# Attention with softmax on eight cores: keys projected one pair ahead, score halves adjacent at first, extra matmuls in the head, pair 0 moved by DMA, x rounded on VectorE, a tail with two sets of banks

## The chip, the cores and the metric

One Trainium2 chip, all 8 cores. Each core takes 4,096 of the 32,768 tokens and runs the same program on its own; no core waits for another. The metric is device microseconds of the slowest core. Engines of a core: PE (TensorE), DVE (VectorE), ACT (ScalarE), POOL (GpSimd), SP (SyncE, which here only issues DMAs); PEld is PE's weight load.

## What is computed

```python
# B, N, D = 512, 64, 128; H, ATT = 8, 32; fp32 in and out
Q, K, V = (jnp.einsum('bnd,hdk->bhnk', x, W) for W in (W_Q, W_K, W_V))
attn = softmax(jnp.einsum('bhnk,bhmk->bhnm', Q, K) * ATT ** -0.5)
ctx = jnp.einsum('bhnm,bhmk->bhnk', attn, V)          # heads side by side: H * ATT = 256
y = relu(ctx + x @ W_res)
```

## The kernel before

A core's tokens are cut into 16 pairs of 256 tokens (a pair is two tiles of 128 tokens, or four items of the batch). x and the weights are split into a rounded part (`x_hi`, `w_hi`) and the rest (`x_lo`, `w_lo`), and a projection is three matmuls into the same bank (`three_products`, L283). The stages of a pair q, which the texts below write with a letter:

- K(q) and Q(q): keys and queries, 6 matmuls of 256 columns each, into `kq_banks` (pair 1 into `vr_banks`); ACT copies them to `kT` and `qT` (`copy_keys` L440, `copy_queries` L444).
- S(q): scores, 64 small matmuls in two halves (`first_scores`, `second_scores`, L320) into `score_banks`. The second half waits for the first (`half_scored`).
- DVE: the row maxima (L553), the subtraction (`shift`, L564), and a transposition by 32x32 blocks (`turn_blocks`, L579). ACT takes the exponential (L472); then 16 DMAs for each two pairs, 10 issued by SP and 6 by POOL, bring the blocks to their partitions (`move_blocks`, L176). Pairs 0, 14 and 15 do without DVE's blocks and the DMAs: PE transposes them by an identity matrix (T(q), `transpose`, L366), and ACT takes the exponential from the bank (L478).
- V(q): values and residual, 6 matmuls of 512 columns into `vr_banks`; ACT copies them to `v_blocks` and `res_sb` (`copy_vr`, L461 and L463).
- A(q): 64 small matmuls (`attend`, L383) give the context and, by a column of ones, the sums. DVE takes reciprocals and scales (`context`, L584 and L590), POOL adds the residual (L252), ACT does relu (`finish`, L487), and SP stores four tiles at a time.

The order is written out by hand: each engine runs `step(s)` for s = 0 to 16, and the tables `VR_PAIRS`, `CTX_PAIRS` and `COPY_VR` say which pairs a step takes. In the middle PE's step s is A(s-5), first half of S(s), K(s+2), second half of S(s), Q(s+2), V(s-2). Ahead of step 0 PE runs 7 matmuls on zeros (`WARM_UPS`, L428), K(0) and Q(0); step 0 holds S(0), K(1), Q(1), K(2), Q(2). ACT rounds x for pair s+4 in step s (`round_x`, L448), POOL takes the rest (`rest_x`, L236), and K waits for that (`x_split`). In the tail the last V's go to `kq_banks` or `vr_banks` in turn, A(14) uses `vr_banks`, and DVE adds the residual of the last two pairs (L609, L614); `add_before_last` first waits until a buffer of `out_sb` has been stored, as there are two of them.

Every wait is a semaphore count, and each engine runs its instructions in order.

## Time and profile before

| | us |
|---|---|
| median of 3 runs of the kernel before (114.34 to 116.56) | 115.72 |
| the profiled execution, device time | 116.54 |
| its span, first to last instruction, slowest core (core 0) | 114.7 |
| spans of the 8 cores | 110.2 to 114.7 |
| busy on core 0: PE, DVE, ACT, POOL | 100.7, 74.1, 81.0, 58.1 |

The profile is of one execution, which took 116.54 us; its slowest core spans 114.7, so 1.84 lie outside the span. PE is busy for 88% of it. A busy time is an average over head, middle and tail, which have different limits, so the rows further down are taken stage by stage.

### The profile page before, as it was taken

How to read it: one execution, taken by the hardware profiler on the slowest of the kernel's cores; microseconds unless marked ns; L12 is line 12 of the kernel's file. 1: busy time of each engine (PE TensorE's matmuls, PEld its weight loads, DVE VectorE, ACT ScalarE, POOL GpSimd, SP SyncE). 2: the span in 40 equal slices, each digit the busy share in tenths (PEclk: the TensorE clock that was granted, in tenths of full speed). 3: DMA queues.
4: the chain of work that ended last, by engine and by line, in shares of the span. 5: the costliest groups of instructions: out<-in, count | busy, mean ns of one | idle time of the engine just before them, and what ended most of it. 6: DMA issues, size and time to landing. Idle time of an engine off the chain costs nothing.

```text
span 114.7 us, 5316 instructions; the slowest of 8 cores (110.2 to 114.7 us)
## 1 busy us (share of the span) xinstructions
PE 100.7 (88%) x2367; PEld 83.1 (72%) x2367; DVE 74.1 (65%) x88; ACT 81.0 (71%) x164; POOL 58.1 (51%) x94
## 2 busy tenths in 40 slices
PE   5697995998989999999999999999999799869700
PEld 2186994976968888888878788888797577667600
DVE  0650800848595969697877879696969483851670
ACT  4104243495989887988979797979797895929722
POOL 7904834039222970977097529743940594044400
PEclk9999999589999999999999999999999999999996
DMA  1879600002210742272727264535553565242755
GB/s 54 227 142 244 253 0 0 0 6 78 76 34 0 209 118 54 50 212 72 234 76 221 49 218 113 163 96 185 155 139 79 197 177 152 49 133 55 189 183 183
DMA packets 10135, 13.98 MB, mean 122 GB/s; under 512 B 2080, under 2 KB 7008, under 8 KB 9984
## 3 DMA queue, kind: packets, MB, share of 16 engines
q1 hardware_dynamic: 8480, 10.82, 32.3%
q0 software_dynamic: 1344, 2.56, 8.4%
q8 instruction: 18, 0.29, 1.2%
q10 hardware_dynamic: 288, 0.26, 0.7%
q14 instruction: 5, 0.04, 0.1%
HBM read 2.62 MB, written 4.19 MB: 59 GB/s over the span
## 4 chain that ended last, share of the span: by engine, by line
PE 73%; DVE 9%; DMA 6%; ACT 6%; issue 3%; POOL 1%; DVEq 0%; ACTq 0%
PE kq_banks L283 26%; PE score_banks L320 18%; PE vr_banks L283 17%; PE ctx_banks L383 10%; DMA out<-out_sb 4%; DVE row_max L553 3%; DMA w_in<-w_t 3%; DVE shifted L564 2%; PE ctx_banks L366 2%; ACT v_blocks L461 1%; ACT qT L444 1%; DVE w_hi L536 1%; ACT probs_t L478 1%; ACT out_sb L487 1%; ACT out_sb L494 1%
## 5 line engine op out<-in xcount | busy, mean ns | idle before, releaser
L553 DVE TENSOR_REDUCE row_max<-score_banks 128x16 f32<-128x1024 f32 x16 | 19.6, 1224 | 26.1 <-PE score_banks L320 26.1
L252 POOL TENSOR_TENSOR out_sb<-res_sb,context_sb 128x512 f32<-128x512 f32 x14 | 18.0, 1287 | 29.6 <-DVE context_sb L590 27.5
L461 ACT ACTIVATE v_blocks<-vr_banks 64x256 f32<-64x256 f32 x56 | 21.5, 384 | 9.6 <-PE vr_banks L283 9.1
L320 PE MATMUL score_banks<-kT,qT 32*64 32x64 f32 x1024 | 23.1, 229 | 1.6 <-DVE shifted L564 0.8
L176 POOL DMA_DIRECT2D probs_t<-probs x42 | 20.9, 503 | 5.7 <-ACT probs L472 5.7
L320 PEld LDWEIGHTS score_banks<-kT,qT 32*64 32x64 f32 x1024 | 18.7, 138 | 6.9 <-issue 2.1
L283 PE MATMUL kq_banks<-x_hi,w_lo 128*128 128x256 f32 x60 | 21.1, 351 | 2.4 <-POOL x_lo L236 1.2
L383 PEld LDWEIGHTS ctx_banks<-v_blocks,probs_t 128*32 128x32 f32 x960 | 14.6, 110 | 6.1 <-issue 6.0
L383 PE MATMUL ctx_banks<-v_blocks,probs_t 128*32 128x66 f32 x960 | 17.0, 222 | 1.5 <-DVE context_sb L590 1.5
L283 PE MATMUL kq_banks<-x_lo,w_hi 128*128 128x256 f32 x60 | 18.3, 306 | 0.0
L283 PE MATMUL kq_banks<-x_hi,w_hi 128*128 128x256 f32 x60 | 18.1, 302 | 0.0
L236 POOL TENSOR_TENSOR x_lo<-x_in,x_hi 128x256 fp32r<-128x256 f32 x15 | 11.0, 737 | 13.4 <-ACT x_hi L448 13.3
L579 DVE STREAM_TRANSPOSE turned<-shifted 128x1024 f32<-128x1024 f32 x13 | 16.2, 1245 | 0.4
L283 PEld LDWEIGHTS kq_banks<-x_hi,w_lo 128*128 128x128 f32 x60 | 12.7, 211 | 5.1 <-DVE w_lo L538 2.0
L564 DVE TENSOR_TENSOR shifted<-score_banks,row_max 128x1024 f32<-128x1024 f32 x13 | 15.9, 1224 | 0.4
L472 ACT ACTIVATE probs<-turned 128x1024 f32<-128x1024 f32 x13 | 13.6, 1050 | 0.0
L283 PEld LDWEIGHTS kq_banks<-x_lo,w_hi 128*128 128x128 f32 x60 | 12.7, 211 | 0.1
L283 PEld LDWEIGHTS kq_banks<-x_hi,w_hi 128*128 128x128 f32 x60 | 12.7, 212 | 0.0
L444 ACT ACTIVATE qT<-kq_banks 128x512 f32<-128x512 f32 x15 | 9.0, 597 | 4.8 <-PE kq_banks L283 4.8
L283 PE MATMUL vr_banks<-w_lo,x_hi 128*128 128x512 f32 x28 | 11.2, 401 | 0.6 <-ACT res_sb L463 0.6
L283 PE MATMUL vr_banks<-w_hi,x_lo 128*128 128x512 f32 x28 | 11.0, 393 | 0.0
L283 PE MATMUL vr_banks<-w_hi,x_hi 128*128 128x512 f32 x28 | 10.9, 390 | 0.0
(61 smaller groups left out, 121.5 us busy)
## 6 DMA issues: line engine op xcount, KB each, us to landing
probs_t<-probs SPq DMA_DIRECT2D x60, 64.0 KB, 2.5
out<-out_sb SPq DMA_DIRECT2D x7, 512.0 KB, 3.6
probs_t<-probs POOLq DMA_DIRECT2D x36, 64.0 KB
x_in<-x_t SPq DMA_DIRECT2D x1, 1024.0 KB, 11.2
x_in<-x_t SPq DMA_DIRECT2D x1, 512.0 KB, 9.2
probs_t<-probs SPq DMA_DIRECT2D x10, 32.0 KB, 2.1
w_in<-w_t SPq DMA_DIRECT2D x2, 128.0 KB, 3.5
x_in<-x_t SPq DMA_DIRECT2D x1, 256.0 KB, 4.6
```

What stands on the lines that cost most here:

```text
L176: eng.dma_start(probs_t[g % P_RING][to:to + BLOCK, n, u, :, :].rearrange("p u hp k -> p (u hp k)"), probs[g % 2][BLOCK * n:BLOCK * n + BLO ...
L236: nc.gpsimd.tensor_tensor(x_lo[:, c], x_in[:, c], x_hi[:, c].bitcast(fp32), ALU.subtract).then_inc(x_split, 1)
L252: nc.gpsimd.tensor_tensor(out_sb[i][:, u, :], res_sb[q % R_RING][:, :, :], context_sb[q % C_RING][:, :, :], ALU.add).then_inc(added, 1)
L283: last = nc.tensor.matmul(psum, stationary, moving, start=(n == 0), stop=(n == 2))
L320: last = nc.tensor.matmul(score[j][N * b:N * b + N, u, 2 * c + i, :], qT[q % 2][rows, c, tok], kT[q % 2][rows, c, tok], start=True, stop=True)
L383: last = nc.tensor.matmul(ctx_of(q)[BLOCK * n:BLOCK * n + BLOCK, u].rearrange("p (j hp) e -> p j hp e", j=2)[:, :, hp, :], probs_t[q // 2 ...
L444: nc.scalar.activation(qT[q % 2][:, :, :], query_psum(q), ACT.Copy).then_inc(queries_copied, 1)
L461: nc.scalar.activation(v_blocks[q % V_RING][64 * j:64 * j + 64, :, b, :, j, 0:ATT], v[:, :, j, :, :], ACT.Copy)
L472: nc.scalar.activation(probs[q // 2 % 2][:, :, u, :].rearrange("p c u k -> p c (u k)"), turned[q % 2][:, :, :], ACT.Exp, scale=SCALE).then ...
L553: nc.vector.tensor_reduce(out=row_max[q % 2][:, :], in_=score_banks[:, :].rearrange("p (h k) -> p h k", k=N), axis=AX.X, op=ALU.max).then_ ...
L564: last = nc.vector.tensor_tensor(shifted[q % 2][:, :].rearrange("p (kh h k) -> p h kh k", kh=2, h=2 * H), score_banks[:, :].rearrange("p ( ...
L579: nc.vector.transpose(turned[q % 2][:, :, :].rearrange("p c q -> p (c q)"), shifted[q % 2][:, :]).then_inc(turns_made, 1)
```

## The change

Step s of PE now projects K(s+1) and Q(s+1), where it was K(s+2) and Q(s+2), and V(s-1), where it was V(s-2). In steps 0 to 4 both halves of S(s) follow each other, ahead of K. Matmuls on zeros stand at five places of the head, 18 in all (`keep_busy`), where there were 7 at one place. Pair 0 goes the way of pairs 1 to 13 (DVE's blocks and DMAs), so T(0) is gone and the first group of moves has full size. x of pairs 4 to 15 is rounded on DVE at the end of steps 0 to 11, and POOL's rest waits for that. Rings of `v_blocks` and `res_sb` have 4 buffers (5 before), `out_sb` 3 (2 before). In the tail all V's stay in `vr_banks`, V(15) stands ahead of T(15), the last four A's follow one another on `kq_banks` and `ctx_banks` in turn, POOL adds the residual of pair 14, and DVE ends pair 15 one tile after the other.

```diff
-    DMA_PAIRS = range(1, PAIRS - 2)
-    VR_PAIRS = {q + 2: [q] for q in range(PAIRS - 4)}
...
+    DMA_PAIRS = range(PAIRS - 2)
+    LAG = 5
+    CTX_PAIRS = {q + LAG: [q] for q in range(PAIRS - 6)}
     CTX_PAIRS.update({LAST: [LAST - 5, LAST - 4], LAST + 1: [LAST - 3, LAST - 2, LAST - 1, LAST]})
...
-    V_RING, R_RING, C_RING, P_RING = 5, 5, 4, 3
+    V_RING, R_RING, C_RING, P_RING, O_RING = 4, 4, 4, 3, 3
...
         def ctx_of(q):
-            banks = vr_banks if q == LAST - 1 else ctx_banks
+            banks = kq_banks if q in (LAST - 3, LAST - 1) else ctx_banks
...
         @block.sync
...
-            store(TILES - 4, 2, last_finished, 1)
-            store(TILES - 2, 1, last_finished, 2)
+            store(TILES - 4, 2, finished, LAST)
+            store(TILES - 2, 1, last_finished, 1)
...
         @block.gpsimd
...
             def rest_x(q):
-                pool.wait_ge(x_rounded, q + 1)
+                if q < 4:
+                    pool.wait_ge(x_rounded, q + 1)
+                else:
+                    pool.wait_ge(more_x_rounded, q - 3)
...
-                    if q < LAST - 1:
+                    if q < LAST:
                         add_residual(q)
...
             set_zeros()
             rest_x(1)
-            set_ones()
             rest_x(2)
             split_vr_weights()
+            set_ones()
             rest_x(3)
...
         @block.tensor
...
+            def keep_busy(n):
+
+                for _ in range(n):
+                    nc.tensor.matmul(ctx_banks[:, 0:512], zeros[:, 0:128], zeros[:, :], start=True, stop=True)
+
             def step(s):
-                if s < LAST:
-                    for q in CTX_PAIRS.get(s, []):
-                        attend(q)
+                if s < LAG:
+
                     first_scores(s)
-                    if s == LAST - 1:
-                        project_vr(LAST - 3)
-                    elif s > 0:
-                        project_keys(s + 2)
                     second_scores(s)
-                    if s == 1:
-                        transpose(0)
                     if s == 0:
-                        for q in (1, 2):
-                            project_keys(q)
-                            project_queries(q)
-                    elif s == LAST - 1:
-                        project_vr(LAST - 2)
+                        keep_busy(3)
+                    project_keys(s + 1)
+                    project_queries(s + 1)
+                    if s == 0:
+                        keep_busy(3)
                     else:
-                        project_queries(s + 2)
-                        for q in VR_PAIRS.get(s, []):
-                            project_vr(q)
+                        project_vr(s - 1)
+                elif s < LAST:
+                    attend(s - LAG)
+                    first_scores(s)
+                    project_keys(s + 1)
+                    second_scores(s)
+                    project_queries(s + 1)
+                    project_vr(s - 1)
                 elif s == LAST:
                     attend(LAST - 5)
                     first_scores(s)
                     project_vr(LAST - 1)
+                    attend(LAST - 4)
                     second_scores(s)
-                    attend(LAST - 4)
                     transpose(LAST - 1)
                 else:
-                    attend(LAST - 3)
+                    project_vr(LAST)
                     transpose(LAST)
-                    project_vr(LAST)
-                    for q in (LAST - 2, LAST - 1, LAST):
+                    for q in (LAST - 3, LAST - 2, LAST - 1, LAST):
                         attend(q)
...
-            for _ in range(WARM_UPS):
-                nc.tensor.matmul(vr_banks[:, 0:512], zeros[:, 0:128], zeros[:, :], start=True, stop=True)
+            keep_busy(8)
             project_keys(0)
+            keep_busy(2)
             project_queries(0)
+            keep_busy(2)
...
         @block.scalar
...
             def step(s):
-                for q in COPY_VR.get(s, []):
-                    copy_vr(q)
+                if s >= 2:
+                    copy_vr(s - 2)
+                if s == LAST:
+                    for q in CTX_PAIRS[s - 1]:
+                        finish(q)
+                    copy_vr(LAST - 1)
                 if s - 1 in DMA_PAIRS:
                     exp(s - 1)
...
-                if s + 4 < PAIRS:
-                    round_x(s + 4)
-                if 1 <= s < LAST - 1:
-                    copy_keys(s + 2)
-                    copy_queries(s + 2)
+                if 1 <= s < LAST:
+                    copy_keys(s + 1)
+                    copy_queries(s + 1)
...
+            finish(LAST - 5)
             copy_vr(LAST)
-            finish(LAST - 3)
-            finish(LAST - 2)
-            for u in range(3):
+            exp_turned_by_pe(LAST)
+            for q in (LAST - 4, LAST - 3, LAST - 2, LAST - 1):
+                finish(q)
+            for u in range(2):
                 finish_last(u)
...
         @block.vector
...
+            def round_x(q):
+                dve.wait_ge(x_loaded[x_load_of(q)], 16)
+                nc.vector.tensor_copy(x_hi[:, columns(q)], x_in[:, columns(q)]).then_inc(more_x_rounded, 1)
...
+                if s + 4 < PAIRS:
+                    round_x(s + 4)
...
-            add_before_last()
-            invert_sums(LAST)
             for u in range(2):
+                invert_last(u)
                 scale_last(u)
-            for u in range(2):
                 add_last(u)
```

What stands on PE at step 1, before (`score_banks` are the scores of pair 1, `kq_banks` the keys of pair 3, the last row T(0)):

```order
L320 MATMUL score_banks<-kT1,qT1 64x64 x16
L283 MATMUL kq_banks<-x_hi,w_lo 128x256
L283 MATMUL kq_banks<-x_lo,w_hi 128x256
L283 MATMUL kq_banks<-x_hi,w_hi 128x256
L283 MATMUL kq_banks<-x_hi,w_lo 128x256
L283 MATMUL kq_banks<-x_lo,w_hi 128x256
L283 MATMUL kq_banks<-x_hi,w_hi 128x256
L320 MATMUL score_banks<-kT1,qT1 64x64 x16
L366 MATMUL ctx_banks<-identity,shifted0 128x128 x8
```

And in the changed kernel (the first row is the end of Q(1), `zeros` are the fillers, the `kq_banks` rows are K(2)):

```order
L280 MATMUL vr_banks<-x_hi,w_hi 128x256
L386 MATMUL ctx_banks<-zeros 128x512 x3
L317 MATMUL score_banks<-kT1,qT1 64x64 x32
L280 MATMUL kq_banks<-x_hi,w_lo 128x256
L280 MATMUL kq_banks<-x_lo,w_hi 128x256
L280 MATMUL kq_banks<-x_hi,w_hi 128x256
```

Both halves of S(1) now stand together ahead of the keys, T(0) is gone, and three fillers stand where S(1) has to wait.

What stands on DVE in steps 4 and 5, before (maximum, shift and turn of pairs 3 and 4, then the context of pair 0):

```order
L553 TENSOR_REDUCE row_max1<-score_banks 128x16 [waits scored]
L564 TENSOR_TENSOR shifted1<-score_banks,row_max1 128x16x2x32 [waits maxed]
L579 STREAM_TRANSPOSE turned1<-shifted1 128x1024 [waits exped,scores_shifted]
L553 TENSOR_REDUCE row_max0<-score_banks 128x16 [waits scored]
L564 TENSOR_TENSOR shifted0<-score_banks,row_max0 128x16x2x32 [waits maxed]
L579 STREAM_TRANSPOSE turned0<-shifted0 128x1024 [waits exped,scores_shifted]
L584 RECIPROCAL inv_sum0<-ctx_banks 128x16 [waits attended]
L590 TENSOR_TENSOR context_sb0<-ctx_banks,inv_sum0 128x512 [waits inverted]
```

And in the changed kernel, from step 4 on (the CAST rounds x of pair 8):

```order
L552 TENSOR_REDUCE row_max0<-score_banks 128x16 [waits scored]
L561 TENSOR_TENSOR shifted0<-score_banks,row_max0 128x16x2x32 [waits maxed]
L576 STREAM_TRANSPOSE turned0<-shifted0 128x1024 [waits exped,scores_shifted]
L615 CAST x_hi<-x_in 128x256 [waits x_loaded4]
L581 RECIPROCAL inv_sum0<-ctx_banks 128x16 [waits attended]
L587 TENSOR_TENSOR context_sb0<-ctx_banks,inv_sum0 128x512 [waits inverted]
L552 TENSOR_REDUCE row_max1<-score_banks 128x16 [waits scored]
L561 TENSOR_TENSOR shifted1<-score_banks,row_max1 128x16x2x32 [waits maxed]
```

A CAST has come between the turn of a pair and the context of the pair five back.

The end of PE's program before, from T(14) on (`kq_banks<-w_lo` and so on is V(15); the `v_blocks` rows are A(12) to A(15)):

```order
L366 MATMUL kq_banks<-identity,shifted0 128x128 x8
L383 MATMUL ctx_banks<-v_blocks2,probs_t0 32x2x33 x32
L366 MATMUL score_banks<-identity,shifted1 128x128 x8
L283 MATMUL kq_banks<-w_lo,x_hi 128x512
L283 MATMUL kq_banks<-w_hi,x_lo 128x512
L283 MATMUL kq_banks<-w_hi,x_hi 128x512
L283 MATMUL kq_banks<-w_lo,x_hi 128x512
L283 MATMUL kq_banks<-w_hi,x_lo 128x512
L283 MATMUL kq_banks<-w_hi,x_hi 128x512
L383 MATMUL ctx_banks<-v_blocks3,probs_t0 32x2x33 x32
L383 MATMUL vr_banks<-v_blocks4,probs_t1 32x2x33 x32
L383 MATMUL ctx_banks<-v_blocks0,probs_t1 32x2x33 x32
```

And in the changed kernel (V(15) is in `vr_banks`):

```order
L356 MATMUL kq_banks<-identity,shifted0 128x128 x8
L280 MATMUL vr_banks<-w_lo,x_hi 128x512
L280 MATMUL vr_banks<-w_hi,x_lo 128x512
L280 MATMUL vr_banks<-w_hi,x_hi 128x512
L280 MATMUL vr_banks<-w_lo,x_hi 128x512
L280 MATMUL vr_banks<-w_hi,x_lo 128x512
L280 MATMUL vr_banks<-w_hi,x_hi 128x512
L356 MATMUL score_banks<-identity,shifted1 128x128 x8
L376 MATMUL kq_banks<-v_blocks0,probs_t0 32x2x33 x32
L376 MATMUL ctx_banks<-v_blocks1,probs_t0 32x2x33 x32
L376 MATMUL kq_banks<-v_blocks2,probs_t1 32x2x33 x32
L376 MATMUL ctx_banks<-v_blocks3,probs_t1 32x2x33 x32
```

V(15) has moved ahead of T(15), and the four A's stand together.

## Rows read from the trace of the kernel before

**Rows 1.** All cores: span, and mean granted TensorE clock.

```profile
core 0: 114.7 us, clock 0.975
...
core 2: 110.2 us, clock 0.985
...
core 4: 113.3 us, clock 0.989
```

**Rows 2.** Core 0, chain of waits: start us, us, what, matmuls.

```profile
5.55 3.07 PE kq_banks L283 x12
...
20.45 1.90 PE ctx_banks L366 x8
...
38.10 1.07 PE ctx_banks L383 x64
...
39.79 0.91 PE kq_banks L283 x6
...
42.23 1.37 PE vr_banks L283 x6
...
43.60 1.07 PE ctx_banks L383 x64
...
111.70 0.75 ACT out_sb L494 x2
```

**Rows 3.** Core 0, timeline: start us, us, engine, line, operation, count [idle before].

```profile
0.81 5.14 POOL L223 MEMSET v_blocks<- 128x1056 f32 x5 [0.29 <-POOLq L665]
...
1.26 3.17 PE L428 MATMUL vr_banks<-zeros 128*128 128x512 bf16 x7 [1.26 <-DVE zeros L632]
...
3.97 1.07 DVE L536 CAST w_hi<-w_in 128x256 fp32r<-128x256 f32 x1 [2.76 <-DMA w_in<-w_t]
...
5.75 0.35 DVE L536 CAST w_hi<-w_in 128x256 fp32r<-128x256 f32 x1
...
9.29 2.35 PE L320 MATMUL score_banks<-kT,qT 32*64 32x64 f32 x64 [0.69 <-ACT qT L444]
```

**Rows 4.** Core 2, timeline of the head.

```profile
7.24 1.48 PE L320 MATMUL score_banks<-kT,qT 32*64 32x64 f32 x64 [0.69 <-ACT qT L444]
...
10.86 0.42 ACT L448 ACTIVATE x_hi<-x_in 128x256 fp32r<-128x256 f32 x1 [3.37 <-DMA x_in<-x_t]
```

**Rows 5.** Core 0, windows: us; PE, PEld, DVE, ACT, POOL busy; clock, DMA, GB/s.

```profile
20.40:22.00 1.60, 1.60 (x13) 1.60 (x9) 1.47 (x2) 0.47 (x1) 0.00 (x0) 0.50 0.00 0
```

**Rows 6.** Core 0, costliest groups: count | busy, mean ns | idle before.

```profile
L252 POOL TENSOR_TENSOR out_sb<-res_sb,context_sb 128x512 f32<-128x512 f32 x14 | 18.0, 1287 | 29.6 <-DVE context_sb L590 27.5
...
L461 ACT ACTIVATE v_blocks<-vr_banks 64x256 f32<-64x256 f32 x56 | 21.5, 384 | 9.6 <-PE vr_banks L283 9.1
...
L579 DVE STREAM_TRANSPOSE turned<-shifted 128x1024 f32<-128x1024 f32 x13 | 16.2, 1245 | 0.4
...
L472 ACT ACTIVATE probs<-turned 128x1024 f32<-128x1024 f32 x13 | 13.6, 1050 | 0.0
...
L444 ACT ACTIVATE qT<-kq_banks 128x512 f32<-128x512 f32 x15 | 9.0, 597 | 4.8 <-PE kq_banks L283 4.8
```

**Rows 7.** Core 0, timeline of a late step and the tail.

```profile
85.43 1.22 DVE L553 TENSOR_REDUCE row_max<-score_banks 128x16 f32<-128x1024 f32 x1 [0.87 <-PE score_banks L320]
...
90.84 7.80 SPq L176 DMA_DIRECT2D probs_t<-probs  x10
...
107.37 1.14 PE L383 MATMUL ctx_banks<-v_blocks,probs_t 128*32 128x66 f32 x64
...
108.43 0.63 ACT L487 ACTIVATE out_sb<-out_sb 128x512 f32<-128x512 f32 x1 [0.60 <-POOL out_sb L252]
...
109.69 0.69 DVE L609 TENSOR_TENSOR out_sb<-res_sb,context_sb 128x512 f32<-128x512 f32 x1 [1.14 <-DMA out<-out_sb]
```

**Rows 8.** Core 4, chain of waits, its last piece.

```profile
108.66 0.75 ACT out_sb L494 x2
```

**Rows 9.** Core 0, DMA issues: count, KB each, median us to landing.

```profile
probs_t<-probs SPq DMA_DIRECT2D x60, 64.0 KB, 2.5
```

More of the change, by code:

```diff
@@ L82, in build_attention_program @@
         context_sb = [sb(f"context_sb{i}", [128, 2, F]) for i in range(C_RING)]
-        out_sb = [sb(f"out_sb{i}", [128, GT, F]) for i in range(2)]
+        out_sb = [sb(f"out_sb{i}", [128, GT, F]) for i in range(O_RING)]
         identity = sb("identity", [128, 128])
@@ L96, in build_attention_program @@
         x_loaded = [sem(f"x_loaded{i}") for i in range(len(X_LOADS))]
-        stored = [sem(f"stored{i}") for i in range(2)]
+        stored = [sem(f"stored{i}") for i in range(O_RING)]
         zeros_set = sem("zeros_set")
@@ L169, in move_blocks @@
         def move_blocks(eng, g, blocks, done):
-            u = slice(GT // 2 if g == 0 else 0, GT)
             for i in blocks:
@@ L204, in _ @@
                 step(s)
-            store(TILES - 4, 2, last_finished, 1)
-            store(TILES - 2, 1, last_finished, 2)
+            store(TILES - 4, 2, finished, LAST)
+            store(TILES - 2, 1, last_finished, 1)
             groups = TILES // GT
-            sp.wait_ge(stored[0], 16 * (groups // 2))
-            sp.wait_ge(stored[1], 16 * (groups // 2 + 2))
+            for i in range(O_RING):
+                stores = len(range(i, groups, O_RING)) + (2 if (groups - 1) % O_RING == i else 0)
+                sp.wait_ge(stored[i], 16 * stores)
         @block.gpsimd
@@ L516, in _ @@
             round_x(2)
[L517 to L519 removed]
+            copy_keys(1)
+            copy_queries(1)
             round_x(3)
[L521 removed]
+            for s in range(PAIRS):
                 step(s)
+            finish(LAST - 5)
             copy_vr(LAST)
[L524 to L526 removed]
+            exp_turned_by_pe(LAST)
+            for q in (LAST - 4, LAST - 3, LAST - 2, LAST - 1):
+                finish(q)
+            for u in range(2):
                 finish_last(u)
[L528 to L529 removed]
+            act.wait_ge(last_finished, 2)
+            act.dma_start(out[(TILES - 1) * TILE:, :],
+                          out_sb[LAST // 2 % O_RING][:, GT - 1, :]).then_inc(stored[LAST // 2 % O_RING], 16)
         @block.vector
@@ L559, in shift @@
                 dve.wait_ge(maxed, q + 1)
-                if q >= 2 and q - 2 not in DMA_PAIRS:
-                    dve.wait_ge(transposed, turned_by_pe(q - 2))
                 if q in DMA_PAIRS:
@@ L621, in step @@
             def step(s):
-                now = CTX_PAIRS.get(s, [])
-                if now:
-                    context(now[0])
+                for q in CTX_PAIRS.get(s, []):
+                    context(q)
                 maxima(s)
@@ L628, in step @@
                     turn_blocks(s)
-                for q in now[1:]:
-                    context(q)
+                if s + 4 < PAIRS:
+                    round_x(s + 4)
             nc.vector.memset(zeros[:, :], 0.0).then_inc(zeros_set, 1)
```

83 lines of the change are left out of this document (32 added, 51 removed).

## Prediction

> **What bounds the kernel now.** I read the cores first. The slowest spans 114.7 us, the fastest 110.2 [rows 1], and the program and the amount of data are the same, so 4.5 us hang on something that differs by core. The chain of waits of core 0 shows where to look: from A(0) at 38.10 to A(1) at 43.60 a step takes 5.50 and is PE from end to end (A 1.07, K 0.91, V 1.37 and so on) [rows 2]. That middle is a PE limit which this change leaves as it is. What can move is the head, up to A(0), and the tail.
>
> The head shows the difference between cores. On core 0 the 12 matmuls of K(0) and Q(0) take 3.07, where 6 take 0.91 later [rows 2], and S(0) takes 2.35, where core 2 needs 1.48 [rows 3, 4]. PE of core 0 thus begins at the lower of its two levels (1.2 GHz); core 2 has the upper one (2.4 GHz) at 7.24 already. The granted clock of core 0 is also 0.50 in 20.40 to 22.00, where T(0) took 1.90 for 8 matmuls [rows 2, 5]. Ahead of its slow start PE did 7 matmuls on zeros until 4.43 and then waited until 5.55 for the split weights [rows 2, 3]; there is also a wait ahead of S(0), 0.69 [rows 3].
>
> In the tail A(15) ends at 107.37 + 1.14 = 108.5 [rows 7], 6.2 ahead of the span's end, and DVE sat 1.14 of that waiting for a store [rows 7]. The last ACT work ends at 111.70 + 0.75 = 112.45; the last store takes the remaining 2.25 [rows 1, 2].
>
> **The head, worked out for core 0.** One more filler ahead of K(0) ends before 5.55: 7 took 3.17, so one is about 0.43 at the lower level [rows 3], and it costs nothing. K(0), two fillers and Q(0) then take 3.07 + 0.86 = 3.93, until 9.48; the copy of the queries takes 0.60 [rows 6] and S(0) starts near 10.15, 0.86 later than the 9.29 of before. That is the price of the fillers. What they buy: PE works from 5.55 to 9.9 without a gap, and core 2, whose S(0) came out fast, tells me that the upper level can be there by then. For S(0) I take the middle of 2.35 and 1.48, 1.9, until 12.05. Three fillers at the upper level are 0.65, K(1) and Q(1) 1.82, until 14.5; the copy of the queries makes it 15.3 with its handing over, under cover of three more fillers. DVE's maximum and shift of pair 0, two operations of about 1.22 [rows 7], are done by then, as is x of pair 1, which POOL must split.
>
> Steps 1 to 4: S 1.48 (the halves now wait for each other with nothing between, as in core 2's S(0)), K and Q 1.82, V 1.37, in all 4.67 of PE. The chain over DVE, S to maximum to shift to the next S, is 1.48 + 1.22 + 1.22 + some 0.2 = 4.1, so it no longer sets the step. DVE's own load is two of 1.22, the turn 1.25 [rows 6] and the new CAST 0.35 [rows 3], 4.05. ACT's is four copies of 0.384 and one of about 0.6, so 2.15, with the exponential 1.05 and two copies of 0.60: 4.4 [rows 6]. All fit, but closely. A(0) starts at 15.3 + 4 x 4.67 = 34.0, against 38.10: **-4.1**. In this T(0) is gone with its 1.90 at the lower level, and pair 2's projections have left step 0; nothing of it is left to add.
>
> Bounds. With the upper level from K(0) on, S(0) starts at 8.7, S(1) at 13.4 and A(0) at 32.1 (-6.0). With the lower level until Q(1) ends, S(0) ends at 12.5, the fillers at 13.8, Q(1) at 16.9, S(1) starts at 17.5 and A(0) at 36.2 (-1.9). I take the value between, as PE then has no gap over 0.3 from 5.55 to the end of step 0, where both cores shown have 0.69 ahead of S(0) [rows 3, 4].
>
> Covers to check: moves of the full first group. The exponential of pair 1 follows the copies of V(0): 20.0 + 2.15 + 1.05 = 23.2; 10 issues on SP take 7.8 [rows 7], and the last, issued 0.8 before that ends, lands 2.5 later [rows 9], at 32.7. A(0) at 34.0 has 1.3 to spare, and an earlier head brings both earlier. POOL's ones and identity move behind the V weights; their first reader is now the copy of V(0) at 20. Rounding of x on DVE is three steps ahead of its K. Core 2's x for pairs 2 and 3 lands at 10.86 [rows 4], and ACT takes that rounding ahead of the copies of K(1) and Q(1): S(1) there starts no earlier than about 12.5. Cores that are quick today therefore gain less than core 0.
>
> **The middle.** Steps 5 to 14 keep their matmuls: 5.50 each. DVE waits 0.87 for S late in the middle [rows 7]. The CAST of 0.35 [rows 3] takes 0.35 of that; ACT loses a rounding. Cost 0, while the CAST waits for nothing. Rings of 4 hold, since A(s-5) and its residual are done a step ahead of the copy that reuses the buffer.
>
> **The tail.** From the start of A(9), before: 38.10 + 9 x 5.50 = 87.6 to 108.5, 20.9. After, counted from A(10), one step of 5.50 later: A and half of S 1.75, V(14) starts at 2.25 when the copies of V(13) are done (2.15), ends 3.65, A(11) 4.7, S(15) 5.4. T(14) and V(15) fill PE to 7.9. DVE does the context of pair 11 (0.95, an estimate from the 0.69 of a 512-column operation [rows 7] and a reciprocal), maximum and shift until 8.35. T(15) ends at 9.45. The four A's take 1.1, and the last two wait for a context each, so A(15) ends near 14.0. Sum 19.5: **-1.4**. Bounds: 0, if the copies of ACT are late at every V, and -2.0, if no wait is left. A(12) needs the moves of pairs 12 and 13: exponential at step 14 + 3.2, 7.8 of issues, landing 1.7 after, so 12.7 after the start of A(9); A(12) starts at 5.5 + 9.45 = 14.95. Covered by 2.
>
> From the end of A(15): POOL adds pairs 12, 13 and 14 one after the other at 1.29 each [rows 6], from 0.95 after the end of A(12), 3.4 ahead; so it ends 1.5 after A(15). Then relu of pair 14 0.63 [rows 7], the two last relus 0.75, the store 2.25 [rows 1, 2]: 5.15, against 6.2: **-1.0**. The wait for a store (1.14) is gone with the third buffer; POOL's add is what is late next. Bounds: -1.8, if POOL's add is not late (DVE's own chain ends 0.8 sooner), and +0.6, if the stores pile up (below).
>
> Sum: 116.54 - 4.1 - 1.4 - 1.0 = 110.0. The profiled execution is 0.8 above the median of 115.72, as the second slowest of four figures, so a median of the changed kernel may lie a little under its own sum; I forecast **109.8 us**.
>
> **Rivals.** (1) Stores end last. Everything after the exponential of pair 15 on ACT now comes within 7 us: two groups of 512 KB, then 512 KB more. For it: core 4 ended its ACT work at 109.41 [rows 8], yet spans 113.3 [rows 1], 3.9 later instead of 2.25, so a tail can be held up by 1.65. Against it: core 0 was not. 110.0 + 1.65 = 111.7.
>
> (2) The fillers don't bring the upper level in time on the slowest core: the upper bound of the head, 2.2 more, 112.2. For it: 7 fillers and 12 projections did not do it on core 0. Against: both had gaps beside them.
>
> (3) All cores get the upper level early: the lower bound of the head, 1.9 less, 108.1. For it: core 2 has it with 7 fillers.
>
> (4) Slower: DVE's CAST and POOL get in each other's way. A CAST of the same form took 1.07 beside POOL's memsets and 0.35 as they ended [rows 3]. If each of 12 CASTs waits for an add of 1.29, DVE's step is 4.05 + 0.95 + 1.29 = 6.3 against 5.50, so 0.8 in each of steps 5 to 11, 5.6, and in steps 0 to 3 (4.05 + 1.29 = 5.3 against 4.67) 0.65 each, 2.6: 118.2. It decides once a CAST waits more than the 0.5 that is left of the 0.87. Against it: at the CAST POOL has nothing to do but issue DMAs, as its rest of x waits for this very CAST and its add for the context that stands behind the CAST on DVE. The Trainium skill's page "SBUF — State Buffer", section "Who interferes with whom", says that a copy or cast of VectorE in a two-port mode and an instruction of GpSimd hold a shared pair of ports in turn, each for its whole length, and that GpSimd's writing of DMA descriptors is held up the same way. The trace agrees for the memsets, with 1.07 against 0.35; by that rule the 6 issues of POOL in even steps could be late by a CAST each, 0.35, which the covers above hold.
>
> (5) The change doesn't do what it says: the level stays low through steps 0 and 1 whatever PE is fed. Then the head gains about nothing, and the tail's 2.4 is left: 114.1.
>
> **How the numbers follow.** Forecast 0.52 (its own range 108.5 to 111.2), rival 1 0.16, rival 2 0.12, rival 3 0.11, rival 4 0.05, rival 5 0.04. A measurement of this kernel tells about 2% from no change, 2.3 us, so faster means under 113.4. The first four are: 0.91, of which I leave 0.04 for two prices at once. The same: rival 5 and that, 0.08. Slower: rival 4, 0.05. The range reaches from below rival 3 to above rival 2, 107.2 to 113.0.
>
> **What would show it.** Right: S(0) of the slowest core near 10 and between 1.5 and 2.3 long, no 0.50 of the granted clock after 12; S(n) to S(n+1) 4.6 to 4.8 in steps 1 to 4; A(0) near 34, A's 5.50 apart; the four last A's within 4.6; the end about 5.2 after A(15), with relu of pair 14 waiting for POOL. Wrong: steps of more than 5.6 in the middle with DVE in front of the scores (rival 4); ACT in front of each S in steps 1 to 4; A(0) or A(12) waiting for moves; a last store that lands 3 or more after its issue (rival 1).

## The result, and the profile after

| us | before | after |
|---|---|---|
| median of 4 runs each | 115.69 | 110.50 |
| lowest to highest | 114.34 to 116.56 | 108.94 to 110.67 |
| the profiled execution | 116.54 | 110.56 |
| its slowest core's span | 114.7 (core 0) | 108.8 (core 3) |

The ratio after to before is 0.956, with a 95% interval of 0.947 to 0.964: faster, by 5.2 us in the median. The forecast was 109.8, from 107.2 to 113.0. The profiled execution took 110.56 where the sum said 110.0; but all three terms of that sum are off, and the errors nearly cancel. (Medians here are over all runs; ratios leave out runs in which one die was slowed or which took over 1.5% more than the fastest of their kernel, so a few rest on fewer runs.) Cores first (span, mean granted clock):

```profile
core 3: 108.8 us, clock 0.986
...
core 6: 108.5 us, clock 0.984
```

The other six lie between 106.3 and 108.1, those of before between 110.2 and 113.3 [rows 1]. Cores 3 and 6 start slowly, as cores 0, 3 and 6 did before. The chain of waits of core 3 (start us, us, what, matmuls) shows the head:

```profile
5.55 1.77 PE kq_banks L280 x6
...
9.48 0.85 PE ctx_banks L386 x2
10.34 0.67 PE score_banks L317 x32
...
11.05 0.69 PE score_banks L317 x32
11.74 0.75 PE ctx_banks L386 x3
12.50 1.43 PE vr_banks L280 x12
...
16.09 1.62 PE kq_banks L280 x12
17.71 1.39 PE vr_banks L280 x6
19.09 0.67 PE score_banks L317 x32
...
32.34 1.07 PE ctx_banks L376 x64
```

Against [rows 2, 3]: K(0), fillers and Q(0) run at the lower pace until 10.3, as forecast, but S(0) then takes 0.67 + 0.04 + 0.69 = 1.40, where before took 2.35, and all that follows runs at the upper pace. The fillers of 512 columns show it too: 0.43 each at 9.48, 0.25 each at 11.74. A step is S 1.40, K and Q 1.62 and V 1.39, 4.41, and A(0) starts at 32.3 instead of 38.1. The stretch of steps 1 to 4 has no lower level in it on any of the eight cores; that of core 3 (us; PE, PEld, DVE, ACT, POOL busy; clock, DMA, GB/s):

```profile
12.40:32.20 19.80, 19.43 (x344) 15.89 (x342) 17.63 (x19) 15.91 (x30) 10.46 (x25) 1.00 0.22 66
```

This answers to [rows 5], where core 0 had 0.50. In the middle A(0) to A(9) take 49.55 on core 3, as on core 0 before. (On core 7 they take 50.47, of which 0.72 is a wait of the kind told of in the last section.) The CAST that came onto DVE, one row of the view of its line (duration min, median, max in ns), and who waited for it:

```profile
L615 DVE CAST x_hi<-x_in x12: 249/252/255, 15.5 to 72.4; 128x256 fp32r<-128x256 f32 x12
...
  POOL x_lo L232: 19.9, 9
```

All twelve took 0.25, less than the 0.35 of [rows 3], so none was held up by POOL. POOL waited for them, 19.9 in all, with nothing else to do. The tail is where the forecast fails. The chain of core 3 again:

```profile
99.51 1.13 PE kq_banks L376 x64
100.64 0.93 PE ctx_banks L376 x63
101.57 3.17 issue
104.73 0.26 PE ctx_banks L376
...
106.18 0.42 ACT out_sb L488
```

63 of the 64 matmuls of A(15) are done by 101.57, the last one starts at 104.73, and in between PE waits for nothing that the profile shows. All eight cores have this gap, 2.3 to 3.2 long. From the start of A(9) to the end of A(15) it is thus 105.0 - 81.9 = 23.1, where before had 20.9 and the forecast 19.5; from there to the end of the span 3.8, where before had 6.2 and the forecast 5.15, since POOL's additions and most stores were done while PE stood.

What does PE wait for? The page's part on DMA queues (packets, MB, share of 16 engines) has a queue of code:

```profile
q8 instruction: 18, 0.29, 1.1%
```

0.29 MB in 18 packets is 16 KB each. On core 3 the last two packets land at 97.93 and 103.22, and PE goes on 1.5 us after each, with A(14) at 99.51 and with the last matmul at 104.73. Counted in order of their start, the wait ahead of A(14) is PE's record 4540 and the weight load of the last matmul is record 4796 of 4799: 256 records apart, so both can be the first of a piece. (On a few cores one record is missing and the count is one lower.) There are 18 such edges, 256 apart, from record 444 to record 4796, as many as there are packets; and in all fourteen profiles of this document no record behind an edge starts less than 1.1 us after its packet has landed. The kernel before has 4795 records in all, so its last matmul stood in front of that edge. The Trainium skill's page "Advanced Engine Details and Errata", section "ISA Cache", says the same of the size: a line is 16 KB, 256 instructions. The experiments test whether this is the cause.

### The profile page after: what moved, and what is told of

It reads as the page before. It is cut to its first block, busy times and chain, and to the rows that moved or that the text cites. A ratio compares the mean times of both kernels' runs of the same rounds, so it can differ in the third digit from the quotient of the medians.

```text
span 108.8 us, 5320 instructions; the slowest of 8 cores (106.3 to 108.8 us)
## 1 busy us (share of the span) xinstructions
PE 97.8 (90%) x2370; PEld 78.7 (72%) x2370; DVE 78.1 (72%) x101; ACT 77.7 (71%) x151; POOL 58.1 (53%) x92
## 4 chain that ended last, share of the span: by engine, by line
PE 82%; DVE 6%; issue 4%; DMA 3%; ACT 2%
PE kq_banks L280 25%; PE vr_banks L280 21%; PE score_banks L317 18%; PE ctx_banks L376 12%; PE ctx_banks L386 3%; DMA w_in<-w_t 3%; PE kq_banks L376 2%; ACT v_blocks L457 1%; DVE context_sb L587 1%; DVE shifted L567 1%; DVE w_hi L535 1%; DVE row_max L552 1%; PE score_banks L356 1%; ACT res_sb L459 1%; DVE inv_sum L581 0%
## 5 line engine op out<-in xcount | busy, mean ns | idle before, releaser
L457 ACT ACTIVATE v_blocks<-vr_banks 64x256 f32<-64x256 f32 x64 | 24.5, 383 | 11.6 <-PE vr_banks L280 11.0
L552 DVE TENSOR_REDUCE row_max<-score_banks 128x16 f32<-128x1024 f32 x16 | 19.6, 1224 | 13.2 <-PE score_banks L317 13.2
L249 POOL TENSOR_TENSOR out_sb<-res_sb,context_sb 128x512 f32<-128x512 f32 x15 | 19.2, 1285 | 14.6 <-DVE context_sb L587 14.3
L232 POOL TENSOR_TENSOR x_lo<-x_in,x_hi 128x256 fp32r<-128x256 f32 x15 | 11.0, 736 | 25.6 <-DVE x_hi L615 19.9
L167 POOL DMA_DIRECT2D probs_t<-probs x42 | 20.9, 505 | 3.3 <-ACT probs L468 3.3
L317 PE MATMUL score_banks<-kT,qT 32*64 32x64 f32 x1024 | 22.2, 223 | 0.5
L317 PEld LDWEIGHTS score_banks<-kT,qT 32*64 32x64 f32 x1024 | 17.8, 132 | 6.0 <-ACT qT L440 2.0
L576 DVE STREAM_TRANSPOSE turned<-shifted 128x1024 f32<-128x1024 f32 x14 | 17.4, 1246 | 0.5
L280 PE MATMUL kq_banks<-x_lo,w_hi 128*128 128x256 f32 x60 | 17.6, 292 | 0.0
L561 DVE TENSOR_TENSOR shifted<-score_banks,row_max 128x1024 f32<-128x1024 f32 x14 | 17.1, 1224 | 0.5
L468 ACT ACTIVATE probs<-turned 128x1024 f32<-128x1024 f32 x14 | 14.7, 1050 | 0.7 <-DVE turned L576 0.7
L280 PE MATMUL vr_banks<-w_lo,x_hi 128*128 128x512 f32 x32 | 12.8, 401 | 0.6 <-ACT res_sb L459 0.6
L280 PE MATMUL vr_banks<-w_hi,x_lo 128*128 128x512 f32 x32 | 12.6, 394 | 0.0
L280 PE MATMUL vr_banks<-w_hi,x_hi 128*128 128x512 f32 x32 | 12.5, 390 | 0.0
```

What stands on the lines that cost most here:

```text
L167: eng.dma_start(probs_t[g % P_RING][to:to + BLOCK, n, :, :, :].rearrange("p u hp k -> p (u hp k)"), probs[g % 2][BLOCK * n:BLOCK * n + BLO ...
L232: nc.gpsimd.tensor_tensor(x_lo[:, c], x_in[:, c], x_hi[:, c].bitcast(fp32), ALU.subtract).then_inc(x_split, 1)
L249: nc.gpsimd.tensor_tensor(out_sb[i][:, u, :], res_sb[q % R_RING][:, :, :], context_sb[q % C_RING][:, :, :], ALU.add).then_inc(added, 1)
L280: last = nc.tensor.matmul(psum, stationary, moving, start=(n == 0), stop=(n == 2))
L317: last = nc.tensor.matmul(score[j][N * b:N * b + N, u, 2 * c + i, :], qT[q % 2][rows, c, tok], kT[q % 2][rows, c, tok], start=True, stop=True)
L457: nc.scalar.activation(v_blocks[q % V_RING][64 * j:64 * j + 64, :, b, :, j, 0:ATT], v[:, :, j, :, :], ACT.Copy)
```

## Experiments

The runs below share a chip and the runs of the kernel before in groups of four, so ratios are compared, and stages of cores whose heads are alike.

**One filler less.** The changed kernel with PE's code one weight load and one matmul shorter:

```diff
                     project_queries(s + 1)
                     if s == 0:
-                        keep_busy(3)
+                        keep_busy(2)
```

> The changed kernel with two instead of three fillers behind keys and queries 1: PE's program is one weight load and one matmul shorter, nothing else changes. Theory (the last matmul of A(15) stands just behind an edge of the 16 KB pieces in which queue q8 brings PE's code, and waits for the last piece): the idle 3.17 us before the last matmul on core 3 (2.3 to 3.2 on all cores) goes, A(15) ends at once with its other 63 matmuls, near 101.7 on a core like core 3; what ends last is then the relu of pair 14, which waits for POOL's additions, so the tail behind A(15) grows from 3.84 back to about 5.1 and the span gives back about 2.0: 108.5 us against 110.5. Rival (what holds the last matmul is a wait of this place for another engine or for context banks): idle time and 110.5 stay, give or take 0.3.

109.22 us (108.78 to 109.70), ratio 0.943 (0.933 to 0.953). The gap is gone on all cores. The chain of core 6, whose S(0) starts at 10.18:

```profile
99.73 1.14 PE kq_banks L376 x64
100.87 0.97 PE ctx_banks L376 x64
101.84 0.20 DVE inv_sum L595
...
102.56 0.97 issue
...
104.67 0.42 ACT out_sb L488
```

A(15) ends at 101.8, 3.2 us sooner than on core 3 of the changed kernel, with a like head. Another trace of an edge is left: here record 4539 is the first weight load of A(14) and 4540 its matmul, which starts 0.58 after its own weights. What waits for the last piece now is PE's closing record, a drain, which is the 4796th here and comes 2.4 to 3.2 us behind the last matmul, where it holds up nothing. The mechanism is as expected; the gain is 1.3 in the medians and not 2.0, as the tail behind A(15) grew to 6.0 to 7.2 and not to 5.1. Two things stand there: DVE's addition of the first tile is long (the 0.97 of "issue" is a part of it), and the last store, issued at 105.12, lands 2.4 later (2.2 to 3.4 on the eight cores), where the changed kernel's landed after 1.7 (1.7 to 2.2).

**The same, but as long.** The third filler becomes a matmul of 8 columns:

```diff
-                        keep_busy(3)
+                        keep_busy(2)
+                        touch(1)
...
+            def touch(n):
+                for _ in range(n):
+                    nc.tensor.matmul(ctx_banks[:, 0:8], zeros[:, 0:128], zeros[:, 0:8], start=True, stop=True)
```

> As the run with one filler less, but the third filler is replaced by a matmul of 8 columns instead of 512, so that PE's program is as long as in the changed kernel. Theory (place of the code's pieces): the idle time of 2.3 to 3.2 us before the last matmul stays on every core, 110.5 us. Rival (it was the filler's own time, 0.2 to 0.4 us in the head, that mattered, by what it shifts): as the run with one filler less, whatever that is.

110.62 us, ratio 0.952 (0.938 to 0.967), and the gap is back on all eight cores. Core 0's chain:

```profile
102.67 2.89 issue
105.57 0.33 PE ctx_banks L376
```

So it is the number of instructions that counts, not the filler's time. The rival falls. The ratios of the three kernels, 0.956, 0.943 and 0.952, have intervals that overlap; it is the gap, there or not on every core, that tells them apart.

**The kernel before, made longer.** First by one matmul of 8 columns ahead of K(0):

```diff
+            nc.tensor.matmul(vr_banks[:, 0:8], zeros[:, 0:128], zeros[:, 0:8], start=True, stop=True)
             project_keys(0)
```

> The kernel before with one matmul of 8 columns more ahead of keys 0, where PE waits for weights: nothing is computed later by it. In the trace of before the records of A(15)'s last matmul are the last two in front of an edge of the code's pieces; now they stand behind it. Theory (code pieces): an idle time of 2 to 3 us appears before the last matmul on every core; some 1 us of it is taken up by the store that DVE's last addition waits for, so the time rises by 1.0 to 2.0 us, to about 117. Rival (the idle time belongs to the new order of the tail): no idle time there, 115.7.

116.27 us, ratio 1.000 (0.993 to 1.007), no gap. The expectation failed, as I had counted the room in front of the edge short by one matmul: the last one still stood in front of it, and the drain behind it was the 4796th record and came 1.7 to 2.0 us later on every core. That bears the theory out rather than the rival. So, with two:

```diff
+            for _ in range(2):
+                nc.tensor.matmul(vr_banks[:, 0:8], zeros[:, 0:128], zeros[:, 0:8], start=True, stop=True)
             project_keys(0)
```

> The kernel before with two matmuls of 8 columns more ahead of keys 0. With one more, the end of A(15) stood still just in front of the edge (its last record was the 4795th, the next one came 2.0 to 2.3 us later); with two more it stands behind. Theory (code pieces): the last matmul of A(15) starts 2.0 us or more after the others on every core, and since in this kernel the last addition waited 1.14 us for a store anyway, the time rises by 0.9 to 2.0, to 117 to 118 where the kernel with one more has 116.3. Rival (only the changed order of the tail can stall there): no gap, 116.

Now the gap is there, on all eight cores, 1.7 to 2.6 long. Core 0's chain:

```profile
107.51 1.06 PE ctx_banks L383 x63
108.58 2.55 issue
111.12 0.26 PE ctx_banks L383
```

The old order stalls as the new one does; the rival falls. The time is not decided: 115.92 us, ratio 0.987 (0.979 to 0.996) from two runs only, and how many cores start slowly differs from run to run. Like for like, core 0 here (S(0) at 9.29, 2.35 long, as on core 0 before) spans 115.8, and 114.7 before: 1.1 for the 2.9 that A(15) ends later.

**The fillers of before.** Seven ahead of K(0), none elsewhere, and ten of 8 columns beside the seven, so that the code is as long as with one filler less:

```diff
-            keep_busy(8)
+            keep_busy(7)
+            touch(10)
             project_keys(0)
-            keep_busy(2)
             project_queries(0)
-            keep_busy(2)
```

(and the two lines `keep_busy(3)` of step 0 out.)

> The changed kernel with the fillers of before: seven of 512 columns ahead of keys 0 and none in the head, ten of 8 columns beside the seven, so that PE's program is as long as in the run with one filler less and the idle time before the last matmul stays away if the theory on the code holds. Theory (the fillers bring the upper clock level early on every core): some cores get it only at 13 to 17 us again, their S(0) takes 1.9 to 2.9 instead of 1.47, and A(0) of the slowest core moves from 32.3 to 34 or later; 110 to 111 us, 1.5 to 2.5 over the run with one filler less. Rival (the fillers bring nothing: order, one pair ahead, adjacent halves do it all): as the run with one filler less within 0.4, S(0) from about 0.5 earlier.

112.75 us, ratio 0.971 (0.956 to 0.986), 3% over the run with one filler less. On cores 2 and 3 the upper level comes at 14.1 only, and core 4 falls back to 0.50 from 14.2 to 17.6. Core 3, two rows of its timeline, and one piece of its chain:

```profile
9.29 2.35 PE L317 MATMUL score_banks<-kT,qT 32*64 32x64 f32 x64 [0.69 <-ACT qT L439]
15.04 1.17 PE L317 MATMUL score_banks<-kT,qT 32*64 32x64 f32 x42 [0.69 <-ACT qT L439]
```

```profile
80.05 1.31 issue
```

But the way is not quite the expected one. Without fillers S(0) starts 0.9 earlier, at 9.29, so A(0), at 32.7, is only 0.5 later than on core 6 of the run with one filler less. (From S(0) to A(0) it needs 23.4, and that core 22.0.) Another 1.3 is a wait at 80.05, at PE's record 3516, which is 4 times 256 ahead of record 4540: an edge again, this time in the middle. With 0.3 in the tail that is the 2.2 between the two profiled executions, so the head is only 0.5 of it. The other three runs took 112.29, 113.21 and 114.97, and what they lost is open, as they have no trace.

**The fillers alone.** The kernel before with fillers at the five places of the changed kernel (8, 2, 2, 3, 3), written into `ctx_banks` behind keys 0:

```diff
-    WARM_UPS = 7
+    WARM_UPS = 8
...
+                        keep_busy(3)
                         for q in (1, 2):
                             project_keys(q)
                             project_queries(q)
+                        keep_busy(3)
...
             project_keys(0)
+            keep_busy(2)
             project_queries(0)
+            keep_busy(2)
```

> The kernel before with the fillers of the changed kernel at the same five places (8, 2, 2, 3, 3), nothing else. Theory (the fillers bring the upper clock level and the order brings the rest): no stretch of 0.50 of the granted clock from 13 to 28 us on any core, S(0) of 1.47 near 10.2 on the slowest core, S(1) some 1.5 earlier than the 16.9 of before, and A(0) of the slowest core at 36.0 to 37.0 instead of 38.0: a third of the head's gain at most. PE's code is 22 records longer, so the last matmuls of A(15) stall, which costs 1.1 on such a core: 115 to 116. Rival (the fillers alone carry the head): A(0) at 34 or earlier.

115.71 us, ratio 1.003 (0.998 to 1.007), with the gap in A(15) on all cores, 1.3 to 2.6 long: from A(9) to the end of A(15) it is 22.6 to 24.7, where before had 20.9, and that takes back what the head gains. The head, from core 3's timeline:

```profile
8.59 1.48 PE L320 MATMUL score_banks<-kT,qT 32*64 32x64 f32 x64 [0.24 <-ACT qT L452]
...
15.07 0.69 PE L320 MATMUL score_banks<-kT,qT 32*64 32x64 f32 x32
...
34.85 1.14 PE L383 MATMUL ctx_banks<-v_blocks,probs_t 128*32 128x66 f32 x64
```

From S(0) to A(0) core 0 of before needed 28.8 [rows 2, 3], this core needs 26.3, and core 3 of the changed kernel 22.0. So the fillers are worth about 2.5 of the way, the order about 4.3, and the later start of S(0) costs 1.0. (No core of this profile starts slowly, so that a slow one behaves like this one is taken over from the changed kernel, whose cores need 22.0 from S(0) to A(0), slow or not.) Neither theory was right on the size: A(0) is at 34.0 to 35.7, ahead of the 36.0 to 37.0 I had expected and, on seven of eight cores, behind the rival's 34. One point missed: cores 5 and 7 have a stretch of 0.50 at 22 to 26, as five cores had before; here core 5:

```profile
21.90:25.10 3.20, 3.20 (x11) 2.76 (x11) 3.13 (x3) 1.24 (x3) 3.04 (x6) 0.50 0.30 81
```

No core has one ahead of A(0) in the profiles of the changed kernel and of its eight variants that keep its fillers. So the fillers alone did not take that away, and fillers and order together did.

**Halves apart.** The run with one filler less, with keys between the halves of the scores in steps 1 to 4:

```diff
                     first_scores(s)
+                    if s > 0:
+                        project_keys(s + 1)
                     second_scores(s)
                     if s == 0:
                         keep_busy(3)
-                    project_keys(s + 1)
+                        project_keys(s + 1)
```

> The run with one filler less (109.2), with keys between the two halves of the scores in steps 1 to 4 as in the kernel before. Theory (adjacent halves take the scores' chain off the path): S(n) to S(n+1) in steps 1 to 4 is S half 0.67, keys 0.8, half 0.69, maximum 1.22, shift 1.22 and some 0.2 = 4.8 to 4.9 instead of 4.41, A(0) 1.6 to 2.0 later, 110.8 to 111.2. Rival (the step there is set by PE's own work, the order of the halves is worth nothing): 4.41 and 109.2.

111.01 us, ratio 0.955 (0.949 to 0.960). A step of core 0, in its chain:

```profile
12.94 0.69 PE score_banks L317 x32
13.63 0.91 PE kq_banks L280 x6
14.54 0.67 PE score_banks L317 x32
...
15.22 1.24 DVE row_max L554
...
16.48 1.24 DVE shifted L563
...
17.86 0.69 PE score_banks L317 x32
```

4.92 per step instead of 4.41, set by the chain over DVE, three times; S(1) to A(0) is 19.2 instead of 17.7. Of the order's 4.3 us, 1.5 are the adjacent halves.

**Rounding on ScalarE.** The run with one filler less, x of pairs 4 to 15 rounded on ACT again:

```diff
+                if s + 4 < PAIRS:
+                    round_x(s + 4)
                 if 1 <= s < LAST:
                     copy_keys(s + 1)
```

> The run with one filler less (109.2), with x of pairs 4 to 15 rounded on ScalarE again, 0.42 us each, ahead of the copies of keys. Theory (in steps 1 to 4 ScalarE has no room: its work of a step is 4.4 of 4.41): steps 1 to 4 take 4.8, A(0) 1.2 to 1.7 later; in the middle its 5.0 + 0.42 still fit into 5.50, no loss; 110.4 to 110.9. Rival (ScalarE's waits cover it, the move to VectorE is worth nothing): steps of 4.41, 109.2. Rival (VectorE's CAST costs something beside POOL in the middle): steps of the middle under 5.50.

110.01 us, ratio 0.945 (0.940 to 0.950). My theory falls: S(1) to A(0) is 17.8 on core 0, one step is 4.56 and the others 4.41, so 0.15 in all, and the ratio is that of the run with one filler less. Adding up ACT's work of a step (4.4 of 4.41) said that there was no room, but ACT may fall behind for the few steps until the step gets 5.50 long, which is argued and not shown. The second rival is not seen either, as the middle is 49.55 in both.

**Two result buffers.** The run with one filler less, with two buffers of `out_sb`:

```diff
-    V_RING, R_RING, C_RING, P_RING, O_RING = 4, 4, 4, 3, 3
+    V_RING, R_RING, C_RING, P_RING, O_RING = 4, 4, 4, 3, 2
```

> The run with one filler less (109.2), with two buffers of results instead of three. Theory of the prediction (the third buffer takes a wait of 1.14 off the tail): POOL's addition of pair 14 and VectorE's of pair 15 wait for the store of pairs 10 and 11, issued at 99.1 on core 6 and landed by 102, so the tail behind A(15) grows by 0 to 1.0. Rival (what moved the wait is the order of the stores): POOL starts the addition of pair 14 at 102.06, when that store has landed, and nothing changes: 109.2.

110.45 us, ratio 0.948 (0.938 to 0.958). Core 1's timeline:

```profile
103.22 1.26 POOL L249 TENSOR_TENSOR out_sb<-res_sb,context_sb 128x512 f32<-128x512 f32 x1 [1.38 <-DMA out<-out_sb]
103.25 1.52 DVE L610 TENSOR_TENSOR out_sb<-res_sb,context_sb 128x256 f32<-128x256 f32 x1 [0.94 <-DMA out<-out_sb]
```

The wait for a store is back, 1.38 on POOL and 0.94 on DVE; the end of the last relu stands 4.6 behind A(15), and 3.3 in the run with one filler less. So the third buffer does take that wait away; in the time it can't be told (0.948 and 0.943, with intervals that overlap). And again DVE's addition is long beside POOL's: 1.52.

**Pair 14 on VectorE.** The run with one filler less with the addition of pair 14 on DVE, ahead of pair 15's context:

```diff
             for q in (LAST - 3, LAST - 2, LAST - 1):
                 context(q)
+            add_before_last()
             for u in range(2):
                 invert_last(u)
```

> The run with one filler less (109.2), with the addition of pair 14 on VectorE, as in the kernel before, instead of POOL. In that run VectorE's addition of the first tile of pair 15 took 1.08 beside POOL's of pair 14, and ended 0.28 after it, where the second tile's took 0.42. Theory (VectorE waits for POOL there): the first tile's addition takes 0.42 to 0.45 again; pair 14 costs VectorE 0.69; relu of pair 14 starts 0.7 earlier; the last relu is within 0.2 of where it was, and the store of pair 14 is out earlier: 108.7 to 109.2. Rival (the addition is long for another reason, the store's or relu's traffic): 1.08 stays, the last relu is 0.7 later, 109.7.

109.98 us, ratio 0.945 (0.939 to 0.950), as the run with one filler less. The changed kernel's addition of the first tile (core 3), and this run's (core 0):

```profile
102.29 1.08 DVE L610 TENSOR_TENSOR out_sb<-res_sb,context_sb 128x256 f32<-128x256 f32 x1
```

```profile
102.55 0.42 DVE L621 TENSOR_TENSOR out_sb<-res_sb,context_sb 128x256 f32<-128x256 f32 x1
```

On core 3 POOL's last addition ran from 101.8 to 103.09, and DVE's ended at 103.37; here POOL has none then. So DVE did wait for POOL. But what it saves, 0.65, is what pair 14 costs on DVE, 0.69, and the last relu starts at 104.04, 2.95 behind A(15), where it was 2.87.

**Stores by pair, and A(12) earlier.** Two tries at a shorter end, both on the run with one filler less. The first stores pairs 10 to 13 one by one:

```diff
-                    if q % 2 == 1 and q < LAST:
+                    if LAST - 5 <= q < LAST - 1:
+                        store(2 * q, 2, finished, q + 1)
+                    elif q % 2 == 1 and q < LAST:
```

> The run with one filler less (109.2), with pairs 10 to 13 stored one by one instead of two by two. Theory (there the last 1 MB of stores, from the relu of pair 13 on, ends last: the store of the last tile, issued at 105.12 on core 6, lands 2.4 us after its issue where it took 1.7 in the changed kernel): pair 12 leaves 1.2 us earlier, pair 10 some 4, and the tail behind A(15) shrinks from 6.0 to 7.2 to about 5.3 to 5.9: 108.2 to 108.7. Rival (the chain over POOL, relu and the last tile's issue ends last): 109.2.

109.68 us, ratio 0.941 (0.935 to 0.947). The tail behind A(15) is 5.7 to 6.6 instead of 6.0 to 7.2, but A(14) starts 2.5 to 3.3 behind A(13) on six of eight cores, where it was 1.7 to 2.5 on all: the code for it lands later. That the earlier stores are in its way is argued, not shown. The second moves A(12) ahead of T(15):

```diff
+                    attend(LAST - 3)
                     transpose(LAST)
-                    for q in (LAST - 3, LAST - 2, LAST - 1, LAST):
+                    for q in (LAST - 2, LAST - 1, LAST):
```

> The run with one filler less (109.2), with A(12) ahead of T(15), where PE stood idle 0.86 us for the shift of pair 15. Theory (from A(12) to A(15) PE runs away from the loading of its code, so what starts earlier there gives the loading time): T(15) is late by 0.3 at most, A(13) follows T(15) by 1.1, the wait ahead of A(14) shrinks from the 0.4 to 1.1 of now, A(15) ends 0.5 to 1.0 earlier, and with the stores behind it the time falls by 0.3 to 0.8, to 108.4 to 108.9. Rival (the stores alone set the end): 109.2. Rival (A(12) waits for the moves of its pair, whose last DMA is issued at 92.8 on core 6 and lands some 2 us later, and holds T(15) up): A(15) later than now.

109.63 us, ratio 0.942 (0.936 to 0.947). Core 0's chain:

```profile
93.74 1.07 PE kq_banks L376 x64
94.81 1.03 PE score_banks L356 x8
...
96.90 0.34 issue
...
98.38 0.96 PE ctx_banks L376 x64
```

From A(9) to the end of A(15) it is 19.1 to 19.6 on the eight cores, where it was 19.8 to 20.6 with one filler less, so the mechanism is as expected; behind it stand 6.1 to 7.5 instead of 6.0 to 7.2. The slowest core of the profile, core 2, lost its time elsewhere (a piece of its chain, then a window with the clock in the third place from the right):

```profile
77.92 1.31 issue
```

```profile
79.70:83.10 3.40, 3.40 (x22) 2.36 (x24) 2.01 (x2) 0.76 (x2) 0.00 (x0) 0.50 0.71 199
```

The wait of 1.31 ends at record 3516, the edge of the run with seven fillers, and 0.5 us later the granted clock falls to 0.50 for 3.4 us; A(0) to A(9) take 52.3 there instead of 49.55. Core 4 of the run with the tiny filler has the same wait, the same stretch and 52.6. That the wait brought the clock down is argued: these are the only two such stretches in the middle of any profile here, but core 3 of the run with seven fillers stood as long and kept the upper level. No gain in time can be told. With one filler less, by pair, and A(12) early, the ratios are 0.943, 0.941 and 0.942: all three lie about 1.3% under the changed kernel's 0.956, the first with an interval that overlaps its own, the others with intervals that just touch it, and they cannot be told from each other.

## Why the prediction was right, and where it was wrong

**The head: right mechanism, size too small.** -5.8 against -4.1, near the bound of -6.0. S(0) starts at 10.3, forecast 10.15, and takes 1.40 where I took the middle, 1.9; K(1) and Q(1) take 1.43 and not 1.82; steps take 4.41 and not 4.67. The step mis-sized is above all the 1.82 for K and Q: 12 matmuls in a row take 1.62 or less, not twice the 0.91 of 6. Four steps give 1.04 of the 1.7 missed, K(1) and Q(1) 0.4 and S(0) 0.5; its later start and longer fillers take 0.2 back. Rivals 2 and 5 (level late, or not at all) are out with the 1.40; rival 3 is half true, as six of the eight cores have the upper level by 6.8, but the slowest two only at 9.5 and 10.2. Two runs price the parts (fillers 2.5, order 4.3 less 1.0 for the later start), and a third gives 1.5 of the order to the adjacent halves. In the new order the fillers are worth less: from S(0) to A(0) 23.4 without them and 22.0 with them, of which the later start takes back 0.9. The rest, 2.8, is T(0) and pair 2's projections gone and V(0) moved, taken together; apart they weren't tried.

**The middle: right.** 49.55 from A(0) to A(9) before and after, but for a wait on core 7. Rival 4 (CAST against POOL) falls: 0.25 each, no wait. Its mechanism is real, though, and stands in a place that I had passed over, below.

**The tail up to A(15): wrong.** The step that failed is "the four A's take 1.1, and the last two wait for a context each, so A(15) ends near 14.0": +2.2 came instead of -1.4. I had taken it that PE always has its next instruction, and put nothing in the sum for loading the code. Put together, the four A's are 512 instructions within about 4.5 us, while the last two pieces of 256 landed 4.5 to 5.3 us apart on the eight cores, and the changed program's last matmul stands behind one more edge. With one matmul less ahead of it the stretch from A(9) is 19.8 to 20.6, near the forecast 19.5; what remains is the wait of A(14) at the edge ahead of it, up to 1.0. Of the signs that I gave, "the four last A's within 4.6" shows it at once: 8.1 from the start of A(12) in the changed kernel, 5.0 with one filler less.

**Behind A(15): right on what goes, wrong on what comes next.** The third buffer did take the wait for a store away, as the run with two shows. In the changed kernel the last chain had 3.8 instead of 5.15, as the gap gave POOL and the stores time, which hid more than half of the gap. Without the gap it is 6.0 to 7.2, and not 5.15: the relu of pair 14 waits 0.98 for POOL, as forecast, but DVE's addition is 0.65 longer beside POOL's, so that DVE and not POOL is last, and the last store lands 2.2 to 3.4 after its issue, not 1.7. That late store is the mechanism of rival 1, which the changed kernel hid, as its last A was late.

That 109.8 lay so near 110.5 was luck: a head too small by 1.7 and an end too small by 1.3 stood against 3.6 of a stall that no step of mine held.

## What to carry to other kernels

When many small matmuls run back to back, count instructions as well as time. Here 256 of PE's records, half of each a weight load, took some 2 us in the A's, while pieces of code landed 4.5 to 5.3 us apart, and a kernel that ended just behind an edge paid 2.3 to 3.2 us for one matmul. Look for "issue" time on PE that nothing releases, and at the landing of the instruction queue's packets beside it, before the cause is put on the order of the work. A wait taken from one engine's end is worth only what the next chain leaves: here late stores and an addition beside POOL took back more than half of what the removed stall gave.

## What the runs showed of the hardware that I had not expected

- PE's code comes in pieces of 16 KB, 256 of PE's records, 4.5 to 5.3 us apart in the changed kernel's tail (97.93 and 103.22 on core 3; 95.88 and 100.86 on core 0). Wherever PE stood at an edge in the fourteen profiles, it went on 1.1 to 1.8 us after a landing. Where A(15) crosses the edge, PE stands for 1.3 to 3.2 us on all eight cores, in either order of the program; where it ends in front of it there is no such gap. One edge in the middle, record 3516, cost time as well: 0.3 to 1.3 us on thirteen of the 112 cores profiled, among them 0.72 on core 7 of the changed kernel, where the landing came late.
- An addition on DVE with both inputs in SBUF took 1.07 to 1.52 beside one of POOL and ended 0.28 after it on every core of every run in which the two met; alone it took 0.42. A multiplication with one input in PSUM (`context_sb`, 0.42 for the same size) was not slowed beside POOL. The Trainium skill's page "SBUF — State Buffer", section "Who interferes with whom", says this of a VectorE instruction with two inputs in SBUF beside a GpSimd instruction that reads SBUF; the runs agree, with 1.08 against 0.42.
- The last store, 128 KB, landed 1.7 to 2.2 us after its issue in the changed kernel, and 2.2 to 3.4 with one filler less, where it follows the other stores more closely. That the stores of a core slow one another is argued from this and not shown.
